# When the next expert's up matrices are loaded in an attention and mixture-of-experts kernel

**Profiler page.** How to read it: one execution, slowest core, us unless ns; L and a number is a source line. 1 busy time by engine, 2 the same in 40 slices (tenths; PEclk the granted TensorE clock), 3 DMA queues, 4 the chain that set the end, 5 groups by cost and what they waited for, 6 DMA issues and landing times. The chain is left out here.

```text
span 1865.3 us, 31730 instructions
## 1 busy us (share of the span) xinstructions
PE 1658.0 (89%) x10822; PEld 1016.4 (54%) x10823; DVE 1193.3 (64%) x2238; ACT 1271.8 (68%) x1422; POOL 323.0 (17%) x306
## 2 busy tenths in 40 slices
PE   7949999999999999999999956379989998999995
PEld 6713333333333333333333323368978997889985
DVE  6846868676777768686877766834444553545564
ACT  7739999999999999999999953023333342433433
POOL 0000000000000000000000021243424424344154
PEclk9969999999999999999999978779999999999998
DMA  5561010101010100101010005122222313323143
GB/s 176 170 183 47 30 29 23 32 19 34 17 34 17 34 24 27 28 23 32 20 34 17 17 23 180 46 68 63 61 59 60 102 14 103 68 58 101 13 124 112
DMA packets 74746, 108.27 MB, mean 58 GB/s; under 512 B 10778, under 2 KB 59715, under 8 KB 74672
## 3 DMA queue, kind: packets, MB, share of 16 engines
q1 hardware_dynamic: 59792, 89.42, 15.1%
q0 software_dynamic: 14880, 17.82, 5.5%
HBM read 75.77 MB, written 35.91 MB: 60 GB/s over the span
## 5 line engine op out<-in xcount | busy, mean ns | idle before, releaser
L690 ACT ACTIVATE probs<-scores 128x1536 f32<-128x1536 f32 (+1 forms) x384 | 520.6, 1379 | 42.8 <-PE scores L620 37.5
L733 DVE TENSOR_REDUCE sums<-expq 128x1 f32<-128x1408 f32 (+6 forms) x448 | 347.4, 828 | 13.0 <-ACT expq L696 13.0
L620 PE MATMUL scores<-aq,ak 98*128 98x512 bf16 (+3 forms) x1280 | 304.0, 352 | 56.9 <-DMA aq<-shift_dram 22.0
L636 PE MATMUL o_ps<-probs,vh 128*32 128x512 f32 (+3 forms) x2560 | 339.1, 542 | 0.0
L1374 ACT ACTIVATE gate<-up_ps 128x512 f32<-128x512 f32 x128 | 76.5, 598 | 327.2 <-PE up_ps L1202 327.2
L620 PE MATMUL scores<-ak,aq 98*128 98x512 bf16 (+3 forms) x1184 | 263.8, 342 | 17.0 <-ACT probs L690 9.0
L696 ACT ACTIVATE expq<-scores 128x1536 f32<-128x1536 f32 x192 | 274.7, 1449 | 2.0
L720 DVE TENSOR_TENSOR hidden<-probs,after 128x384 f32<-128x384 f32 x128 | 70.9, 554 | 238.9 <-ACT probs L690 238.9
L620 PEld LDWEIGHTS scores<-aq,ak 98*128 98x128 bf16 x1280 | 96.6, 98 | 230.2 <-ACT probs L690 73.2
L620 PEld LDWEIGHTS scores<-ak,aq 98*128 98x128 bf16 x1184 | 91.0, 98 | 238.5 <-ACT expq L696 94.7
L1202 PE MATMUL up_ps<-xeT_hi,wup_hi 128*128 128x512 f32 x512 | 203.1, 397 | 18.3 <-issue 13.5
(11 more groups left out here) (241 smaller groups left out, 2607.7 us busy)
## 6 DMA issues: line engine op xcount, KB each, us to landing
raw<-w_T SPq DMA_DIRECT2D x16, 1024.0 KB, 7.4
split_dram<-parts SPq DMA_DIRECT2D x48, 256.0 KB, 2.9
aq<-split_dram SPq DMA_DIRECT2D x192, 64.0 KB
raw<-wg_T SPq DMA_DIRECT2D x8, 1024.0 KB, 4.9
ak<-split_dram SPq DMA_DIRECT2D x32, 192.0 KB
xT<-x_T SPq DMA_DIRECT2D x8, 512.0 KB, 4.9
ak<-split_dram SPq DMA_DIRECT2D x32, 128.0 KB
x_sb<-x_tok SPq DMA_DIRECT2D x1, 4096.0 KB, 25.2
```

The costliest lines, as they stand in the source:

```text
L620: last = nc.tensor.matmul(dst[:, at:at + w], still, moving[0:KS, lo:lo + w], start=True, stop=True, skip_group_check=True)
L636: last = nc.tensor.matmul(dst[32 * r:32 * r + 32, BLK - w:BLK], vh[j % 2][:, k, :], probs[:, m % P_RING, at:at + w], start=first, stop=Tru ...
L690: last = nc.scalar.activation(probs[:, m % P_RING, 0:w], src[:, 0:w], ACT.Exp, scale=HD ** -0.5)
L733: last = nc.vector.tensor_reduce(sums[:, j % 2, col:col + 1], expq[:, n % X_RING, at:at + w], AX.X, ALU.add)
```

**Timings so far.**

| | before |
|---|---|
| median of 3 runs | 1867.17 us (1865.07 to 1868.34) |
| the profiled execution's own time | 1867.23 us |
| its span | 1865.3 us |
| mean granted TensorE clock | 0.960 |
| TensorE busy | 1658.0 us (89%) |
| ScalarE busy | 1271.8 us (68%) |
| VectorE busy | 1193.3 us (64%) |
| GpSimd busy | 323.0 us (17%) |
| moved by DMA | 108.27 MB, mean 58 GB/s |

**Reference program.**

```python
x = L0_attn_content                                   # (2, 2048, 256)
x = _layernorm(x + _L0_attn_ref(x, Wq, Wk, Wv))
# in the experts, for each of 8:
pre  = jnp.einsum('ech,edh->ecd', expert_inputs, ff_pre_act_weight)   # 256 -> 1024
gate = jnp.einsum('ech,edh->ecd', expert_inputs, gate_weight)
expert_out = jnp.einsum('ecd,ehd->ech', pre * jax.nn.silu(gate), ff_post_act_weight)
x = _layernorm(x + combined)
```

**Change tried.** SyncE's queue waits for another event before it issues the two loads of the next expert's up matrices. Before, it waited until the current expert's up matrices were split, which is near the end of the expert ahead. Now it waits until TensorE has made two of the current expert's 16 up products. `up_ready` counts one for every product, and TensorE makes an expert's first product only after it has itself waited for the split. The load of the down matrix behind it keeps its own wait.

```diff
                     e = i * 2 + (j + 1)
-                    sp.wait_ge(w1_split, count(4, i, j, 4))
+                    sp.wait_ge(up_ready, count(2 * FC, i, j, 2))
                     load_up(sp, e)
                     sp.wait_ge(w2_split, count(1, i, j, 1))
                     load_down(sp, e)
```

**Predicted.** TensorE was taken to bound the kernel from 1228 us. Savings of 8.0 and 3.6 us, together 11.6, led from 1867.2 to 1855.6; one microsecond taken off the gain for gathers and code pieces gave 1856.6 us, range 1852 to 1866.

**Effect.** The edit hardly moved the run time (-0.23%).

| | before | after |
|---|---|---|
| median of 20 runs each | 1866.68 us (1863.93 to 1870.85) | 1861.93 us (1860.40 to 1864.53) |
| the profiled execution's own time | 1867.23 us | 1862.30 us |
| its span | 1865.3 us | 1860.4 us |

The ratio is 0.9977, with a 95% interval of 0.9970 to 0.9984: the kernel became 4.75 us faster (by the interval 3.0 to 5.6 us). The forecast was 10.6 us, so the direction was right and the size was not; the time lies inside the range of 1852 to 1866 us.

A forecast was written before the change was run, and what follows sets the result against it.

The forecast's parts named there:

- The first failed step: At the two loop jumps, TensorE's pauses shrink from 6.0 to an estimated 2.0 us each, small transfer plus change-over.
- A small transfer's 1.7 us to landing: Time of a small DMA transfer on quiet queues, cited in estimating the pause left at each loop jump.
- The term of 8.0 us: Forecast saving from shortening TensorE's two pauses at the loop jumps: 8.0 us for two.
- The second failed step: Behind the two pauses, 96 matmuls avoid the reduced clock (23.55 us against 21.77): 1.8 us twice, 3.6 together.
- The strongest way to the other side: Behind each jump, the late load delays code fetches, stopping engines inside the expert: 1871 us; slower was given 0.08.
- The other six loads change nothing: Delaying the other six up-matrix loads changes nothing that TensorE waits for; no saving was counted.

**Why the prediction was right in its cause and wrong in its size.**

**The cause, right.** The prediction said that TensorE's two pauses of about 6 us, where the loop over pairs of experts jumps back, are a code fetch standing behind the 2 MB load of the next up matrices, and that a later load would shorten them. They fell from 6.11 to 3.30 us and from 5.85 to 3.48 us. At the first jump the instruction packet of 16 KB started 1.7 us after the last matmul with the load early, and 1.1 us ahead of it with the load late: 2.8 us of delay, equal to the 2.8 us that the pause lost. The packet is TensorE's: with TensorE's loop written out, and the load early, there is none from 1370 to 1388 us. With half the load early the pauses were 4.31 and 4.36 us. With TensorE's loop written out and the load early there was no pause, and 1848.57 us instead of 1865.91. This is the main cause of the measured 4.75 us: two code fetches no longer wait about 2.5 to 2.8 us for the DMA engines, 5.2 us of pause together.

**The first failed step: "Each pause should shrink from 6.0 to an estimated 2.0 us, small transfer and change-over".** The bare pause is 3.3 to 3.5 us. From the start of the packet to TensorE's restart it is 4.4 to 4.6 us in the traces of both kernels, although the packet itself takes 1.04 us; only 1.1 us of it lie ahead of the pause. A small transfer's 1.7 us to landing did not price this: with no packet on any queue from 1381 to 1384 us TensorE still stood. The term of 8.0 us measured 5.2 us. Each jump also takes a second instruction packet: at the first jump it starts 3.2 us behind the first one in the changed kernel, 1.2 us ahead of the restart, and 4.1 us behind it in the kernel before, 0.2 us ahead. It takes 0.9 us, so in the kernel before the restart did not wait for its end. What else fills the 3.3 us between the first packet's end and the restart is not shown.

**The second failed step: "a short pause should spare that, 1.8 us twice, 3.6 together".** It spared nothing and cost 1.4 us more. A pause of 3.3 us still brings the granted clock down. Windows of 5 us in the kernel after; the columns are start:end, length, busy time of TensorE, its weight loads, VectorE, ScalarE and GpSimd (with the number of instructions), granted clock, DMA share, GB/s:

```profile
1377.00:1382.00 5.00, 5.00 (x43) 4.82 (x41) 1.78 (x3) 1.34 (x2) 0.00 (x0) 1.00 0.01 3
1382.00:1387.00 5.00, 1.70 (x5) 1.40 (x5) 2.13 (x5) 0.00 (x0) 4.03 (x3) 0.75 0.10 8
1387.00:1392.00 5.00, 5.00 (x14) 3.89 (x14) 0.54 (x1) 0.60 (x1) 4.06 (x3) 0.57 0.65 77
```

The clock is 1.00, then 0.75, then 0.57, near 0.5, which is the level of 1.2 GHz, with TensorE busy all through the third window. Matmuls of 512 columns then start every 0.43 us instead of every 0.23 (timeline of TensorE after; start us, length us; the last lines are at full clock again):

```profile
1385.90 0.63 PE L1202 MATMUL up_ps<-xeT_hi,wup_lo 128*128 128x512 f32 x1
1386.33 0.63 PE L1202 MATMUL up_ps<-xeT_lo,wup_hi 128*128 128x512 f32 x1
...
1391.40 0.40 PE L1202 MATMUL up_ps<-xeT_lo,wup_hi 128*128 128x512 f32 x1
1391.63 0.40 PE L1202 MATMUL up_ps<-xeT_hi,wup_hi 128*128 128x512 f32 x1
```

The Trainium skill, page "TensorE: Matmul & The Clock Gate", section "Wait — 56ns, not 53.3ns?", states 426.7 ns from start to start for 512 columns on the cold array; the trace agrees with 0.43 us.

What decides is when the full clock comes back. At the first jump that was 9.6 us after the last work with the long pause, 9.4 us with the short one and 9.5 us with half the load early, so the earlier restart was spent on more matmuls at half clock: 14 slow ones instead of 8, and a block of 24.85 us instead of 23.56. At the second jump it came back after 9.0, 7.2 and 10.0 us, with blocks of 23.55, 23.62 and 24.63. Why it comes back then and not sooner is not shown. The third pause put down to issue, 1.35 us long inside an expert, left the block behind it at 22.06 us, near full clock. The kernels together (us), each from one profiled execution:

| | first jump: pause + block | second jump: pause + block |
|---|---|---|
| load early | 6.11 + 23.56 = 29.67 | 5.85 + 23.55 = 29.40 |
| half early | 4.31 + 24.40 = 28.71 | 4.36 + 24.63 = 28.99 |
| load late (the change) | 3.30 + 24.85 = 28.15 | 3.48 + 23.62 = 27.10 |
| no jump | 0 + 21.77 | 0 + 21.77 |

The change won 1.52 + 2.30 = 3.8 us here, where 11.6 were forecast: 2.8 of the missing 7.8 are the bare fetch, 5.0 are the clock. The span fell by 4.9 us. Of the other 1.1 us, 1.0 lies before the first expert's products began (1228.22 to 1227.25 us). The runs give no sign that this is the change's: with an early load that start was anywhere from 1225.69 to 1228.22 us, with a late one from 1227.17 to 1227.60.

**The strongest way to the other side** (the load meeting code fetches just behind the jump and stopping an engine inside the expert) did not happen: no new wait of TensorE appeared, and in the changed kernel the load begins 8.7 us after the restart, not 5.4, because the first products run slow.

**"The other six loads change nothing", borne out but miscounted.** The prediction said this of six loads. There are seven and two stand at jumps, so five others. With the three loads in the second experts of the pairs back at their old place, and the other four late, the kernel took 1862.48 us with pauses of 3.09 and 3.60 us, as with the whole change. The remaining two, in the loop's first expert and behind the loop, were not tried alone.

**What to carry to other kernels.**

A pause put down to issue, that is to nothing the profile shows, where a loop jumps back is worth a look at the instruction queue's packets: when they start, and what fills the DMA engines then. Keeping a large load away from that moment is a one-line gain (4.75 us for two jumps here), but writing the loop out on the engine that bounds the kernel took the fetch, the pause and the slow clock away together (17.3 us, from 1865.91 to 1848.57). When a pause on TensorE is only shortened, count pause and the matmuls behind it as one: here 5.2 us off the pauses left 3.8 us, since the clock was lowered all the same.

**What the runs showed of the hardware that was not expected.**

- From the start of the 16 KB instruction packet to TensorE's first matmul behind the jump it takes 4.4 to 4.6 us, whether the DMA engines are full at its start (102.5% from 1381 to 1384.5 us) or idle; the packet takes about 1 us of that. Each of the jumps takes two packets, 3.1 to 4.1 us apart.
- The packet did not wait for the whole load: it started at 1384.80 us in the kernel before, while the load's second half, issued at 1379.34, landed 8.4 us after its issue. One instruction packet was delayed by 2.8 us with 2 MB queued ahead (2.5 us at the second jump) and by about 1.0 us with 1 MB. Which of the bytes it has to let pass is not shown.
- With a pause of 3.1 us TensorE came back at half clock, with 15 slow matmuls behind it; with a pause of 6.1 us there were 8.
- A load of 2 MB in flight beside TensorE, with 12.00 of 12 us busy from 1374 to 1386 us in the written-out kernel, slowed its matmuls by nothing: 21.77 us for 96, as without a load.
